# Edges grouped once by blocks of 125 source nodes, and a pair stage that runs over the groups, in a four-layer GNN kernel on one core

## The chip, the core and the metric

The kernel runs on one core of one Trainium2 chip. The core has five engines with queues of their own: PE (matmuls, with its weight loads shown as PEld), DVE (vector), ACT (activation), POOL (which here issues every gather and scatter by index) and SP (which issues the plain transfers). They meet at semaphores. The metric is the device time of one execution in microseconds. The kernel before took 9865.27 us, the median of three runs (9864.77 to 9870.56).

## What is computed

A graph of 3125 nodes with 64 channels and 103,125 edges, sorted by destination, passes through four residual layers. `h` is a layer norm and relu of `x` ahead of each.

```
h = relu(layernorm(x)); x = x + gatv2(gelu(gatv2(h, 4 heads)), 1 head)
h = relu(layernorm(x)); x = x + relation attention(h, src, dst, edge_type)
h = relu(layernorm(x)); x = x + two weighted neighbour averages(h, edge_weight)
h = relu(layernorm(x)); x = x + pairs(h, src, dst, basis)
...
def pairs(p, idx_i, idx_j, basis):        # idx_i = src, idx_j = dst
    p1 = tanh(p @ pp_W + pp_b)
    h = concat([p1[idx_i], p1[idx_j]]) @ pi_W1 + pi_b1
    h = (h @ pi_W2).reshape(-1, 64, 8)
    i1 = einsum('ecb,eb->ec', h, basis)   # basis: 8 numbers of the edge
    i2 = tanh(i1 @ ii_W + ii_b)
    return p.at[idx_i].add(i2)
```

The change leaves all of this as it is. The first three layers sum over the destination, by which the edges are sorted. The pair layer sums over the source, by which they are not.

## The kernel before

The edges are cut into 825 tiles of 125 (`ET`), and five tiles (`BT`) make a block: 165 blocks, in rings of five (`RING`) buffers. `ring_blocks` writes the first and the last ring out and loops over those between. Five passes over the edges run one after the other: `edge_pass` for gat1 (four heads, rows of 260 numbers), gat2, the relation layer (rel), gcn0 and gcn1, and then `pair_pass`. Every stage ends in a barrier over all engines, so a stage's time adds to the next one's. A program is written for two widths of the window of destinations (`NARROW`, `FULL`) and chosen at run time by `span`; these inputs take the narrow one.

In `edge_pass` SP loads per block the source indices, then what the attention passes need (L681 to L700). In gcn0 it issues after the fifth block's indices five stores of zeros into the five copies of `sums` (L704, L705). POOL gathers the source rows, five per block (L717), and reuses a slot of the ring when PE has summed it up (`agg_done`). PE, DVE and ACT turn the rows into messages and sum them by destination.

`pair_tables` makes two tables per node: `pair_rows` with the source half of the first product, stored in bf16 parts that add up to fp32 (512 bytes a row), and `pair_win` with the destination half already expanded to 512 columns. `pair_pass` then runs per tile: POOL gathers the source rows (L1303); PE turns them (L1341), expands them with `w_stack` in three bf16 products of 512 columns (L1358) and adds the destination window in a fourth (L1360); DVE multiplies the 64 x 8 result by the edge's basis (L1470) and sums over the eight (L1476); ACT takes the tanh. To sum by source, DVE builds for each block a matrix of equal sources (L1441) and from it which edge is the first of its source in the tile (L1450, L1454, L1457, L1465); PE sums equal sources by that matrix (L1369), ACT copies the sums out (L1402), and POOL adds them to one of five DRAM copies by a scatter that accumulates (L1314), so that no two transfers in flight write to one copy. Edges that are not the first of their source go to spare rows. `finish_pairs` loads the five copies and adds them to `x` (L1506, L1515).

## Time and profile before

| what | value |
| --- | --- |
| median of three runs | 9865.27 us |
| lowest and highest run | 9864.77, 9870.56 us |
| span of the profiled execution | 9866.0 us |
| gat1 pass, from its first gather to its last sum | 230 to 1906 us |
| gat2 pass | 2001 to 3370 us |
| relation pass | 3487 to 4715 us |
| gcn0 and gcn1 passes | 4770 to 5840, 5840 to 6891 us |
| tables of the pair layer | 6924 to 7097 us |
| pair pass | 7097 to 9800 us |
| loading and adding the five copies, output | 9800 to 9866 us |

A page of the profile gives each engine's busy time over the span. That is a mean over stages with different limits, so the rows further down cut the span at the stages. A row of a group of instructions gives its count, its busy time, the mean of one and the idle time just before it with what ended it. A row of a table by stretch gives the stretch and its length, for each engine the busy time and, in brackets, the instructions, then the granted clock, the busy share of the DMA engines and their GB/s. A timeline row gives the start, the time taken, the instruction and, in brackets, how long the engine stood idle before it and what released it. TensorE's granted clock is 1.00 at 2.4 GHz and 0.50 at 1.2 GHz.

### The profile page before, as it was taken

What the parts mean: (1) busy time and instruction counts of PE and PEld (TensorE: products, weight loads), DVE (VectorE), ACT (ScalarE), POOL (GpSimd) and SP (SyncE); (2) the same over time, 40 slices, a digit from 0 to 9 for tenths busy, and PEclk for the clock granted to TensorE, in tenths of its full rate; (3) what the DMA queues carried; (4) which work ended last, traced back from release to release, by engine and by line L of the source; (5) the groups of instructions that cost most, each with busy time, mean ns of one, the idle gap of its engine ahead of it and who ended that gap; (6) DMA issues with size and microseconds to landing.
All of it is one profiled execution on the core that took longest, in us unless ns stands there. A gap on an engine that the chain in (4) does not pass through costs nothing. (4 is left out here: it accounts for less than half of the span.)

```text
span 9866.0 us, 155530 instructions
## 1 busy us (share of the span) xinstructions
PE 6017.6 (61%) x35874; PEld 4078.1 (41%) x35874; DVE 5015.6 (51%) x11498; ACT 1940.9 (20%) x7316; POOL 6362.7 (64%) x5791
## 2 busy tenths in 40 slices
PE   2999999879999857777212121212555555555553
PEld 1777777645555534444211111111233333333332
DVE  2666666656666557777211111111366666666664
ACT  1322222234444311111000000000222222222221
POOL 0544444255565467777577767776188888888885
PEclk7999999855555555555555555555577677777776
DMA  2333333222222122222111111111244444444443
GB/s 70 87 83 85 84 84 85 51 40 37 36 37 36 25 38 39 39 39 39 39 27 27 27 27 27 27 27 25 73 64 64 65 65 64 64 64 64 65 65 53
DMA packets 738211, 507.05 MB, mean 51 GB/s; under 512 B 503822, under 2 KB 623999, under 8 KB 738115
## 3 DMA queue, kind: packets, MB, share of 16 engines
q0 software_dynamic: 290400, 301.12, 18.9%
q1 hardware_dynamic: 446611, 204.49, 8.8%
q8 instruction: 36, 0.59, 0.0%
q10 hardware_dynamic: 1104, 0.36, 0.0%
q14 instruction: 60, 0.49, 0.0%
HBM read 447.39 MB, written 57.66 MB: 51 GB/s over the span
## 5 line engine op out<-in xcount | busy, mean ns | idle before, releaser
L717 POOL DMA_INDIRECT gat_src_rows<-gat_rows,gat_idx x1650 | 1639.1, 993 | 1536.9 <-PE gat_ps_agg L789 956.6
L717 POOL DMA_INDIRECT gcn_src_rows<-gcn_rows,gcn_idx x1650 | 1558.8, 945 | 610.9 <-issue 499.1
L1314 POOL DMA_INDIRECT sums<-pairs_out,pairs_to_rows x825 | 1349.4, 1636 | 260.8 <-issue 234.7
L789 PE MATMUL gcn_ps_agg<-gcn_weighted,gcn_src_rows 125*64 125x32 f32 x3300 | 412.1, 293 | 1726.1 <-DMA gcn_src_rows<-gcn_rows,gcn_idx 1726.1
L717 POOL DMA_INDIRECT rel_src_rows<-att_rows,rel_idx x825 | 977.0, 1184 | 310.5 <-issue 243.2
L789 PEld LDWEIGHTS gcn_ps_agg<-gcn_weighted,gcn_src_rows 125*64 125x64 f32 x3300 | 377.0, 223 | 1761.2 <-issue 1603.7
L1470 DVE TENSOR_TENSOR pairs_prod<-pairs_ps_full,pairs_basis 125x512 f32<-125x512 f32 x825 | 566.8, 687 | 968.8 <-PE pairs_ps_full L1360 967.9
L1358 PE MATMUL pairs_ps_full<-w_stack,pairs_hid 128*125 128x512 bf16 x2475 | 980.7, 521 | 60.4 <-DVE pairs_prod L1470 60.0
L745 PE MATMUL gat_ps_e<-gat_pos,att 128*4 128x125 f32 (+1 forms) x4950 | 966.1, 310 | 73.0 <-ACT gat_pos L869 54.2
L1303 POOL DMA_INDIRECT pairs_src_rows<-pair_rows,pairs_idx x825 | 830.9, 1007 | 254.3 <-issue 221.3
L912 DVE TENSOR_TENSOR acc<-acc,gcn_ps_agg 64x32 f32 x330 | 59.3, 180 | 1759.5 <-PE gcn_ps_agg L789 1759.5
L1341 PE MATMUL pairs_ps_turn<-identb,pairs_src_rows 125*128 125x125 bf16 x1650 | 290.5, 271 | 1015.6 <-DMA pairs_src_rows<-pair_rows,pairs_idx 1015.6
L1007 DVE TENSOR_TENSOR_SCAN gat_fore<-gat_reset,gat_carry,gat_logit 4x625 f32<-4x625 bf16 (+1 forms) x328 | 494.6, 1508 | 740.0 <-ACT gat_logit L857 613.9
L765 PE MATMUL gat_ps_m<-ident,gat_src_rows 125*128 125x125 f32 (+1 forms) x2475 | 749.9, 351 | 131.0 <-DVE gat_spread L937 81.1
L1341 PEld LDWEIGHTS pairs_ps_turn<-identb,pairs_src_rows 125*128 125x128 bf16 x1650 | 206.7, 152 | 1039.7 <-issue 914.7
L1476 DVE TENSOR_REDUCE pairs_i<-pairs_prod 125x64 f32<-125x576 f32 x825 | 621.3, 753 | 28.4
L789 PE MATMUL gat_ps_agg<-gat_weighted,gat_src_rows 125*128 125x64 f32 (+1 forms) x4950 | 628.1, 287 | 5.2 <-DVE gat_weighted L928 5.2
L1391 ACT COPY pairs_hid<-pairs_ps_turn 128x250 bf16<-128x250 bf16 x825 | 306.2, 371 | 1625.6 <-PE pairs_ps_full L1360 1221.3
L789 PEld LDWEIGHTS gat_ps_agg<-gat_weighted,gat_src_rows 125*128 125x128 f32 (+1 forms) x4950 | 583.4, 206 | 10.9 <-DVE gat_weighted L928 5.6
L765 PEld LDWEIGHTS gat_ps_m<-ident,gat_src_rows 125*128 125x128 f32 (+1 forms) x2475 | 392.7, 159 | 467.6 <-issue 241.2
L768 PE MATMUL gat_ps_m<-gat_spread,gat_windows 96*128 96x125 bf16 (+1 forms) x2475 | 572.9, 251 | 0.0
L1369 PEld LDWEIGHTS pairs_ps_sum<-pairs_i,pairs_same 125*125 125x125 f32 x1650 | 398.4, 249 | 376.1 <-issue 306.3
(210 smaller groups left out, 11110.9 us busy)
## 6 DMA issues: line engine op xcount, KB each, us to landing
pairs_src_b<-in_src SPq DMA_DIRECT2D x165, 305.2 KB
gat_rel_b<-rel_row SPq DMA_DIRECT2D x330, 117.2 KB
gat_src_rows<-gat_rows,gat_idx POOLq DMA_INDIRECT x1650
gcn_src_rows<-gcn_rows,gcn_idx POOLq DMA_INDIRECT x1650
rel_rel_b<-rel_row SPq DMA_DIRECT2D x165, 117.2 KB
pairs_rel_b<-rel_row SPq DMA_DIRECT2D x165, 117.2 KB
pairs_windows<-pair_win SPq DMA_DIRECT2D x165, 96.0 KB, 2.3
rel_src_rows<-att_rows,rel_idx POOLq DMA_INDIRECT x825
```

Of the source, the lines that this page charges most:

```text
L717: pool.indirect_dma_start(src_rows[:, s, j, :], None, ps_.rows, bass.IndirectOffsetOnAxis(ap=idx[:, s, j:j + 1], axis=0)).then_inc(gathere ...
L745: mm = pe.matmul(to, ps_.relu[:, c, :] if many else ps_.relu[:, :], pos[:, j % 2, c, :], start=(not many), stop=(c == CH - 1))
L765: pe.matmul(to, src_rows[0:ET, s, j, ps_.chunks[c][0]:ps_.chunks[c][0] + CW], core.ident[0:ET, 0:ET], start=True, stop=False, is_transpose ...
L768: mm = pe.matmul(to, windows[:, s % XR, j // G, w, c * CW:(c + 1) * CW], spread[:, s, j * ET:(j + 1) * ET], start=False, stop=(w == NPART ...
L789: mm = pe.matmul(to, left(j), right(j), start=(j == tiles[0]), stop=(j == tiles[-1]))
L1007: v.tensor_tensor_scan(fore[:, :], reset[:, s % XR, 0:BE], logit[:, s, :], carry[:, (s - 1) % RING:(s - 1) % RING + 1] if inner or k > 0 e ...
L1303: pool.indirect_dma_start(src_rows[:, s, j, :], None, core.pair_rows, bass.IndirectOffsetOnAxis(ap=idx[:, s, j:j + 1], axis=0)).then_inc(g ...
L1314: pool.indirect_dma_start(core.sums[c], bass.IndirectOffsetOnAxis(ap=to_rows[:, s, j:j + 1], axis=0), out[:, c, :], None, bounds_check=NP ...
L1341: mm = pe.transpose(turn_ps[j % 2][:, h, 0:ET], src_rows[0:ET, s, j, h * P:(h + 1) * P], core.identb[0:ET, 0:ET])
L1358: pe.matmul(to, hid[:, j % 2, h, :], core.w_stack[:, i, :], start=(i == 0), stop=False)
L1470: v.tensor_tensor(prod[:, j % 2, :, 0:NBASIS], full[j % 2].rearrange("e (c b) -> e c b", b=NBASIS), basis[:, s, j, :].unsqueeze(1).to_broa ...
L1476: v.tensor_reduce(i1[:, j % 2, :], prod[:, j % 2, :, :], AX_X, ALU.add).then_inc(i1_done, 1)
```

## The change

A new stage, `sort_edges`, follows `prepare`. It puts every edge into one of 25 groups (`NB`) by its source node divided by 125. DVE compares the group numbers with each of the 25, PE counts edges per group and tile column, DVE sums the counts up, and PE and DVE work out each edge's place: its group's start plus its rank. A group has room for 34 tiles of 128 slots (`CT`, `SLOT`, `CAP` = 4352); if one needs more, `span` is raised and the wide program runs. The records (`meta`: eight basis numbers, source within the group, destination, two weights; 48 bytes) go to DRAM in the old order, `sorted` is filled with empty records, and the places are stored.

The gat1 pass then moves the records of three tiles of each block and the gat2 pass those of the other two: SP loads records and places of the block, and POOL writes each record to its place with a scatter of 125 rows after the block's five gathers. In gcn0 the five stores of zeros give way to one transfer, which reads the source column of all 108,800 sorted records, 4 bytes from each 48, into `sorted_rel`. `sorted_tables` turns that column into rows in DRAM (`sorted_src`) and makes the two halves of the first product, the source half as windows (`pair_u`) and the destination half as rows of 256 bytes (`pair_v`).

`sorted_pairs` takes the place of `pair_pass` and `finish_pairs`. Per group SP loads the 4352 records, the source row spread over 125 partitions and the group's 125 rows of `pair_u`, into one of two buffers, for a later group when all products of the group two back are done. POOL only gathers destination rows. Four tiles make a turn (`GROUPS`, nine in a group of nodes, the last with two). PE transposes the gathered rows in fp32 and adds the source half by three bf16 products with the matrix `from_src`; ACT copies the result; PE expands each tile with `w_basis` in fp32; DVE multiplies and sums as before; ACT takes one tanh per turn; and PE adds up the group's sums in one PSUM bank, by the matrix `to_src` that DVE builds once per turn. The 125 sums of a group go straight into `x`.

```
+NB = 25
+CT = 34
+SLOT = 128
+CAP = CT * SLOT
+MW = 12
...
+GROUPS = [(g, min(g + 4, CT)) for g in range(0, CT, 4)]
...
+def sort_edges(core):
...
+                sp.dma_start(basis[:, :, :].rearrange("p t b -> p (t b)"), a["basis_t"]).then_inc(loaded, 16)
+                sp.wait_ge(padded, 2)
+                sp.dma_start(core.sorted.rearrange("(b p r) c -> p b (r c)", p=P, r=CT),
+                             pad[:, :, :].rearrange("p r c -> p (r c)").unsqueeze(1).to_broadcast([P, NB, CT * MW])
+                             ).then_inc(stored, 16)
+                sp.wait_ge(meta_done, 5)
+                sp.dma_start(core.meta_rows, meta[:, :, :].rearrange("p t c -> p (t c)")).then_inc(stored, 16)
+                sp.wait_ge(placed, 1)
+                sp.dma_start(core.place_rows, place_i[:, :]).then_inc(stored, 16)
...
+                    pe.wait_ge(in_done, c + 1)
+                    for h, (lo, hi) in enumerate(HALVES):
+                        mm = pe.matmul(count_ps[h][0:NB, 0:hi - lo], pick[:, NB - 1 - c:2 * NB - 1 - c], is_in[:, c, lo:hi],
...
+                        to = rank_ps[c % 2][h][0:ET, 0:hi - lo]
+                        pe.matmul(to, tri[:, :], is_in[:, c, lo:hi], start=True, stop=False)
+                        pe.matmul(to, one, base_hi[:, lo:hi], start=False, stop=False)
+                        mm = pe.matmul(to, one, base_lo[:, lo:hi], start=False, stop=True)
...
+                for c in range(NB):
+                    v.tensor_scalar(is_in[:, c, :], group_b[:, :], float(c), None, ALU.is_equal).then_inc(in_done, 1)
...
+                    for h, (lo, hi) in enumerate(HALVES):
+                        v.scalar_tensor_tensor(to[:, lo:hi], rank_ps[c % 2][h][0:ET, 0:hi - lo], float(CAP * c),
+                                               is_in[:, c, lo:hi], ALU.add, ALU.mult).then_inc(taken, 1)
...
+                        v.tensor_tensor(place[:, :], place[:, :], part[:, c % 2, :], ALU.add).then_inc(added, 1)
...
-def edge_pass(core, ps_, win, acc, den, side=()):
...
+                    if moved:
+                        wait(sp, moved_out[s], moved_before + q * (16 * MB), met=idx_in[s])
+                        sp.dma_start(meta[:, s, :, :].rearrange("p t c -> p (t c)"),
+                                     core.meta_rows[:, bass.ds(k * (BT * MW) + lo * MW, MB * MW)]).then_inc(meta_in[s], 16)
+                        sp.dma_start(place[:, s, :], core.place_rows[:, bass.ds(k * BT + lo, MB)]).then_inc(meta_in[s], 16)
...
-                        for to, of in side:
-                            sp.dma_start(to, of).then_inc(side_done, 16)
+                        with nc.allow_non_contiguous_dma(reason="one column of the sorted rows"):
+                            for to, of in side:
+                                sp.dma_start(to, of).then_inc(side_done, 16)
...
+                        wait(pool, meta_in[s], q * 32 + 32, met=idx_in[s])
+                        for j in range(MB):
+                            pool.indirect_dma_start(core.sorted,
+                                                    bass.IndirectOffsetOnAxis(ap=place[:, s, j:j + 1], axis=0),
+                                                    meta[:, s, j, :], None, bounds_check=NB * CAP - 1, oob_is_err=True
+                                                    ).then_inc(moved_out[s], 16)
...
+def sorted_tables(core, h_t):
...
+                        pe.matmul(ps[i % 2][:, 0:hi - lo], core.w_pp[:, :], h_t[:, lo:hi], start=True, stop=True
...
+                        pe.transpose(turn_ps[i % 2][0:hi - lo, 0:SLOT], core.sorted_rel[:, lo:hi], core.ident[:, :]
...
+                        sp.dma_start(core.sorted_src[lo * SLOT:hi * SLOT].rearrange("(t e) -> t e", e=SLOT),
+                                     row[0:hi - lo, i, :]).then_inc(stored, 16)
...
+        node_tables(core, "sorted_uv", lambda c, t: p1[:, t * ET:(t + 1) * ET],
+                    [[core.w_pair[:, 0, :]], [core.w_pair[:, 1, :]]], core.b_pair[0:1, :], D, [(1, 0, D, 0)], (0, 0, D),
+                    lambda pool, row: None,
+                    lambda row, part: [(node_rows(core.pair_v, (0, D)), row[:, :, :])] + window_stores(core.pair_u, part))
...
+def sorted_pairs(core):
...
+                    if not isinstance(k, int) or k > 1:
+                        met(sp, prod_done, (k - 1) * CT, bias_in, 16)
+                        met(sp, to_src_done, (k - 1) * NG, bias_in, 16)
+                        met(sp, spread_done, k - 1, bias_in, 16)
+                        met(sp, hid_made, (k - 1) * NG, bias_in, 16)
+                    rows = core.sorted.rearrange("(b t p) c -> b p t c", p=SLOT, t=CT)
+                    sp.dma_start(meta[:, s, :, :], rows[bass.ds(k, 1), :, :, :].rearrange("b p t c -> p (b t) c")
+                                 ).then_inc(group_in[s], 16)
+                    sp.dma_start(src_row[:, s, :], as_row(core.sorted_src)[:, bass.ds(k * CAP, CAP)].to_broadcast([ET, CAP])
+                                 ).then_inc(group_in[s], 16)
+                    sp.dma_start(u[:, s, :, :], core.pair_u[bass.ds(k * ET, ET), :, :]).then_inc(group_in[s], 16)
...
+                        for t in range(lo, hi):
+                            pool.indirect_dma_start(v_rows[:, s, t, :], None, core.pair_v,
+                                                    bass.IndirectOffsetOnAxis(ap=idx[:, s, t:t + 1], axis=0)
+                                                    ).then_inc(gathered[s][g], 16)
...
+                def first_half(k, s, q, g):
...
+                    for t in range(lo, hi):
+                        pe.matmul(to[:, (t - lo) * SLOT:(t - lo + 1) * SLOT], v_rows[:, s, t, :], core.ident[:, :],
+                                  start=(t == lo), stop=False, is_transpose=True, skip_group_check=True)
+                    for i in range(PARTS):
+                        mm = pe.matmul(to[:, 0:(hi - lo) * SLOT], u[:, s, i, :], from_src[:, s, lo * SLOT:hi * SLOT],
+                                       start=False, stop=(i == PARTS - 1), skip_group_check=True)
...
+                def expand(k, s, g):
...
+                    for t in range(lo, hi):
+                        if not isinstance(k, int) or k * CT + t - (FB - 1) > 0:
+                            pe.wait_ge(prod_done, k * CT + t - (FB - 1))
+                        pe.matmul(full[turn(s, t)][:, :], hid[:, slot2(s, g), (t - lo) * SLOT:(t - lo + 1) * SLOT],
+                                  core.w_basis[:, :], start=True, stop=True).then_inc(full_done, 1)
...
+                def sums(k, s, g):
...
+                    pe.wait_ge(to_src_done, k * NG + g + 1)
+                    pe.wait_ge(i2_done, k * NG + g + 1)
...
+                    for t in range(lo, hi):
+                        mm = pe.matmul(sum_ps[s], to_src[:, g % SR, t - lo, :], i2[:, slot2(s, g), t - lo, :],
+                                       start=(t == 0), stop=(t == CT - 1))
...
+                def body(k, s, q):
+                    for g in range(NG):
+                        first_half(k, s, q, g)
+                        at = before(k, s, g, 1)
+                        if at:
+                            expand(*at)
+                        at = before(k, s, g, 2)
+                        if at:
+                            sums(*at)
...
+                    act.copy(hid[:, slot2(s, g), 0:(hi - lo) * SLOT], hid_ps[slot2(s, g)][:, 0:(hi - lo) * SLOT]
...
+                    act.activation(i2[:, slot2(s, g), 0:hi - lo, :], i1[:, slot2(s, g), 0:hi - lo, :], ACT.Tanh
...
+                def edges(k, s, q):
+                    v.wait_ge(group_in[s], q * 48 + 48)
+                    if not isinstance(k, int) or k > 1:
+                        v.wait_ge(hid_made, (k - 1) * NG)
+                    v.tensor_copy(idx[:, s, :], meta[:, s, :, META_DST]).then_inc(idx_done, 1)
+                    v.tensor_scalar(from_src[:, s, :], src_row[:, s, :], core.iota_col[0:ET, 0:1], None, ALU.is_equal
...
+                def back(k, s, g):
...
+                        v.wait_ge(sum_done, k * NG + g - (SR - 1))
+                    v.tensor_tensor(to_src[:, g % SR, 0:hi - lo, :],
+                                    core.iota_row[:, 0:ET].unsqueeze(1).to_broadcast([P, hi - lo, ET]),
+                                    meta[:, s, lo:hi, META_SRC:META_SRC + 1].to_broadcast([P, hi - lo, ET]),
+                                    ALU.is_equal).then_inc(to_src_done, 1)
...
+                def basis_sums(k, s, g, t):
...
+                    v.wait_ge(full_done, k * CT + t + 1)
...
+                    v.tensor_tensor(prod[:, t % 2, :, 0:NBASIS],
+                                    full[turn(s, t)].rearrange("e (c b) -> e c b", b=NBASIS),
+                                    meta[:, s, t, 0:NBASIS].unsqueeze(1).to_broadcast([P, D, NBASIS]),
+                                    ALU.mult).then_inc(prod_done, 1)
+                    v.wait_ge(prod_done, k * CT + t + 1)
...
+                    v.tensor_reduce(i1[:, slot2(s, g), t - lo, :], prod[:, t % 2, :, :], AX_X, ALU.add).then_inc(i1_done, 1)
...
+                def add_sums(k, s):
+                    v.wait_ge(sum_done, (k + 1) * NG)
+                    to = core.x[:, bass.ds(k, 1), :].rearrange("p a c -> p (a c)")
+                    v.tensor_tensor(to, to, sum_ps[s], ALU.add).then_inc(added, 1)
...
+                def body(k, s, q):
+                    for g, (lo, hi) in enumerate(GROUPS):
+                        back(k, s, g)
+                        for t in range(lo, hi):
+                            basis_sums(k, s, g, t)
+                        if g == 1 and (not isinstance(k, int) or k < NB - 1):
+                            edges(k + 1, 1 - s, q + s)
+                        if g == 3 and (not isinstance(k, int) or k > 0):
+                            add_sums(k - 1, 1 - s)
...
+                                 ((0, P), (P, 2 * P))), win, acc, den, moved=(0, 3) if win == NARROW else None)
...
+        edge_pass(core, Pass("gat2", core.gat2_rows, D + 2, 1, core.att2, core.gat2_win), win, acc, None,
+                  moved=(3, BT) if win == NARROW else None)
...
+                    sides = [(core.sorted_rel[:, :].unsqueeze(2),
+                              core.sorted.rearrange("(t p) c -> p t c", p=SLOT)[:, :, META_SRC:META_SRC + 1])]
+                edge_pass(core, Pass(f"gcn{i}", core.gcn_rows[i], D), win, acc, None, sides if i == 0 else ())
...
+        if win == NARROW:
+            sorted_tables(core, h_t)
+        else:
+            pair_tables(core, win, h_t)
+    if win == NARROW:
+        sorted_pairs(core)
+    else:
+        pair_pass(core, win)
+        finish_pairs(core, win)
...
+        sort_edges(core)
```

On POOL, in the gat1 pass before: the five gathers of each block.

```order
L717 DMA gat_src_rows<-gat_rows,gat_idx 128x260 x5
L596 REGISTER_ALU
L717 DMA gat_src_rows<-gat_rows,gat_idx 128x260 x5
L596 REGISTER_ALU
L717 DMA gat_src_rows<-gat_rows,gat_idx 128x260 x5
```

On POOL, at the same place now (`sorted` is the target of the scatter, `gat_meta` its rows, `gat_place` its indices).

```order
L896 DMA gat_src_rows<-gat_rows,gat_idx 128x260 x5
L902 DMA sorted<-gat_meta,gat_place 108800x12 x3
L761 REGISTER_ALU
L896 DMA gat_src_rows<-gat_rows,gat_idx 128x260 x5
L902 DMA sorted<-gat_meta,gat_place 108800x12 x3
```

Three scatters now stand between the last gather of a block and the first of the next.

On PE, in the middle of the pair pass before: one tile after the other.

```order
L1341 MATMUL pairs_ps_turn<-identb,pairs_src_rows 128x125 x2
L1358 MATMUL pairs_ps_full<-w_stack,pairs_hid 125x512 x3
L1360 MATMUL pairs_ps_full<-pairs_windows,pairs_spread 125x512
L1369 MATMUL pairs_ps_sum<-pairs_i,pairs_same 125x64
L1341 MATMUL pairs_ps_turn<-identb,pairs_src_rows 128x125 x2
L1358 MATMUL pairs_ps_full<-w_stack,pairs_hid 125x512 x3
```

On PE, in the middle of a group of the pair stage now.

```order
L1873 MATMUL pairs_s_ps_hid<-ident,pairs_s_v_rows 64x128 x4
L1876 MATMUL pairs_s_ps_hid<-pairs_s_from_src,pairs_s_u 64x512 x3
L1886 MATMUL pairs_s_ps_full<-w_basis,pairs_s_hid 128x512 x4
L1896 MATMUL pairs_s_ps_sum<-pairs_s_i,pairs_s_to_src 125x64 x4
L1873 MATMUL pairs_s_ps_hid<-ident,pairs_s_v_rows 64x128 x4
L1876 MATMUL pairs_s_ps_hid<-pairs_s_from_src,pairs_s_u 64x512 x3
```

Four bf16 products per tile became one fp32 expansion and three products per four tiles, and the order repeats every four tiles.

On DVE, in the first group of the pair stage now, at the end of its second turn.

```order
L1966 TENSOR_TENSOR pairs_s_prod<-pairs_s_ps_full,pairs_s_meta 128x64x8
L1973 TENSOR_REDUCE pairs_s_i<-pairs_s_prod 128x64
L1948 CAST pairs_s_idx<-pairs_s_meta 128x34
L1949 TENSOR_SCALAR pairs_s_from_src<-pairs_s_src_row,iota_col 125x4352
L1956 TENSOR_TENSOR pairs_s_to_src<-iota_row,pairs_s_meta 128x500
```

The indices and the source matrix of the next group (L1948, L1949) stand after eight tiles of this one, and all later tiles stand behind their wait for the loads.

## Rows read from the trace of the kernel before

**Rows 1.** Busy time of each engine, share of the span, instructions (the page).

```profile
PE 6017.6 (61%) x35874; PEld 4078.1 (41%) x35874; DVE 5015.6 (51%) x11498; ACT 1940.9 (20%) x7316; POOL 6362.7 (64%) x5791
```

**Rows 2.** Table by stage: engines in the order PE, PEld, DVE, ACT, POOL.

```profile
230.00:1906.00 1676.00, 1639.61 (x14685) 1222.67 (x14685) 1093.48 (x2805) 491.91 (x1486) 808.04 (x825) 0.99 0.33 83
2001.00:3370.00 1369.00, 1287.46 (x5997) 728.72 (x5998) 875.14 (x2102) 608.54 (x2281) 831.11 (x825) 0.50 0.21 37
6924.00:7097.00 173.00, 94.00 (x178) 42.16 (x178) 41.66 (x100) 45.89 (x115) 3.07 (x2) 0.51 0.25 69
7097.00:9800.00 2703.00, 1512.92 (x6600) 986.94 (x6600) 1631.92 (x2972) 549.57 (x2475) 2180.59 (x1651) 0.70 0.41 64
9800.00:9866.00 66.00, 0.00 (x0) 0.00 (x0) 10.95 (x6) 0.00 (x0) 0.00 (x0) 0.50 0.33 74
```

**Rows 3.** Groups of POOL's gathers and scatters (the page).

```profile
L717 POOL DMA_INDIRECT gat_src_rows<-gat_rows,gat_idx x1650 | 1639.1, 993 | 1536.9 <-PE gat_ps_agg L789 956.6
...
L1314 POOL DMA_INDIRECT sums<-pairs_out,pairs_to_rows x825 | 1349.4, 1636 | 260.8 <-issue 234.7
...
L1303 POOL DMA_INDIRECT pairs_src_rows<-pair_rows,pairs_idx x825 | 830.9, 1007 | 254.3 <-issue 221.3
```

**Rows 4.** Timeline of POOL, first gather of a block in gat1 and in gat2.

```profile
1008.43 0.94 POOL L717 DMA_INDIRECT gat_src_rows<-gat_rows,gat_idx  x1 [3.57 <-PE gat_ps_agg L789]
...
2501.19 0.97 POOL L717 DMA_INDIRECT gat_src_rows<-gat_rows,gat_idx  x1 [2.08 <-PE gat_ps_agg L789]
```

**Rows 5.** Timeline of DVE in the pair pass.

```profile
8526.23 0.69 DVE L1470 TENSOR_TENSOR pairs_prod<-pairs_ps_full,pairs_basis 125x512 f32<-125x512 f32 x1 [0.34 <-PE pairs_ps_full L1360]
8526.96 0.75 DVE L1476 TENSOR_REDUCE pairs_i<-pairs_prod 125x64 f32<-125x576 f32 x1
8527.63 0.80 DVE L1441 TENSOR_TENSOR pairs_same<-pairs_src_b,pairs_idx 125x625 f32<-125x625 int32 x1
```

**Rows 6.** Table by stretch, columns as in rows 2.

```profile
6924.00:6926.00 2.00, 1.18 (x3) 0.45 (x4) 0.00 (x0) 1.22 (x1) 0.00 (x0) 1.00 0.00 0
6926.00:6928.00 2.00, 2.00 (x4) 0.51 (x3) 0.00 (x0) 1.41 (x3) 0.00 (x0) 0.59 0.00 0
7000.00:7020.00 20.00, 20.00 (x24) 5.40 (x22) 14.82 (x24) 12.97 (x24) 0.00 (x0) 0.50 0.18 61
7040.00:7060.00 20.00, 0.00 (x0) 0.00 (x0) 0.00 (x0) 0.00 (x0) 0.00 (x0) 0.50 0.34 121
```

**Rows 7.** Timeline of PE: norm5, first table product, pair pass, a sum of gat1.

```profile
6917.87 5.40 PE L471 MATMUL norm_ps_tp<-ident,h 125*64 125x125 f32 x25 [21.28 <-DVE h L451]
6924.82 9.32 PE L1184 MATMUL pair_ps_p<-h_t,w_pp 64*64 64x500 f32 x14 [1.55 <-PEq L92]
...
8502.21 0.39 PE L1341 MATMUL pairs_ps_turn<-identb,pairs_src_rows 125*128 125x125 bf16 x2 [5.32 <-DMA pairs_src_rows<-pair_rows,pairs_idx]
8502.43 1.51 PE L1358 MATMUL pairs_ps_full<-w_stack,pairs_hid 128*125 128x512 bf16 x3
...
8507.14 0.81 PE L1358 MATMUL pairs_ps_full<-w_stack,pairs_hid 128*125 128x512 bf16 x3
...
1004.82 1.44 PE L789 MATMUL gat_ps_agg<-gat_weighted,gat_src_rows 125*128 125x64 f32 x11
```

**Rows 8.** SP's zero stores; the gather behind them; stores and loads, min/median/max ns.

```profile
4770.77 40.32 SPq L705 DMA_DIRECT2D sums<-zeros  x5
...
4823.63 0.94 POOL L717 DMA_INDIRECT gcn_src_rows<-gcn_rows,gcn_idx  x1 [22.24 <-DMA gcn_idx<-in_src_t]
...
L556 SPq DMA_DIRECT2D pair_rows<-pair_u_part x12: 252/2034/2576, 6957.9 to 6982.4; - x12
...
L1506 SPq DMA_DIRECT2D last_got<-sums x5: 311/8761/8837, 9800.1 to 9826.7; - x5
```

**Rows 9.** Timeline of DVE in the first stage.

```profile
34.07 0.64 DVE L228 TENSOR_SCALAR prep_reset_n<-prep_reset_n 55x1875 bf16<-55x1875 bf16 x1
...
35.99 1.02 DVE L237 TENSOR_TENSOR relw<-relw,prep_term 125x825 f32<-125x825 f32 x1
```

312 lines of the change are left out of this document (305 added, 7 removed).

## The prediction

> **What bounds the kernel now.** I read the busy times of the whole run first [rows 1]. POOL leads with 6362.7 us, PE has 6017.6, yet neither fills the span of 9866.0, so the limit changes from stage to stage. The table by stage says where [rows 2]. In the gat1 pass PE works 1639.61 of 1676 us at a granted clock of 0.99 (the 2.4 GHz level), and POOL only 808.04: PE sets the pace. In gat2 PE is at 0.50 (1.2 GHz) and still busiest, 1287.46 of 1369. In the pair pass POOL is busy 2180.59 us of 2703 while DVE has 1631.92 and PE 1512.92.
>
> That POOL sum has two instructions per tile, a gather of 1007 ns and an accumulating scatter of 1636 ns [rows 3]. Between two POOL transfers lie about 0.30 us of issue. 825 x (1.007 + 1.636 + 0.60) = 2675 us: the pass is POOL-bound to within 28 us. After it come five loads and adds and the output store, 66 us [rows 2]. The two gat passes show how much room POOL has there: in each block its first gather waits 3.57 us (gat1) or 2.08 us (gat2) for PE to free the slot [rows 4].
>
> **The change, part by part**, against the profiled span 9866.0 (the median of the runs is 9865.27, the same for this purpose).
>
> *Sorting stage, all new, nothing beside it.* It loads 4.1 MB and stores 5.2 MB of padding and 5.0 MB of records on one queue. At the 121 GB/s of the store stretch at 7040 [rows 6] that is 118 us, and 0.4 MB of places at the end 3 more. The arithmetic runs beside it: 25 comparisons of 825 bf16 values (0.64 us for 1875, so 0.28 each, 7 us) and 25 rounds that go over 825 values twice at about 1.02 us, 51 us [rows 9], after a load of 34 us: about 100. **+121**, between 110 and 150.
>
> *Three scatters per block in gat1, two in gat2, on POOL behind the gathers.* No row shows a plain scatter of 48 B rows. From below: a gather of the gat passes, 993 ns; from above: the accumulating scatter, 1636 ns, which also writes by index under a bounds check but adds as well [rows 3]. I take 1.2, because the add is missing and the check and the direction are not. With 0.30 issue each costs 1.5. gat1: five gathers are 808.04/165 + 5 x 0.30 = 6.40 us per block; with three scatters 10.90. PE needs 1639.61/165 = 9.94, so POOL becomes the limit: 165 x 10.90 and some 24 outside the blocks = 1822, **+147** (at 0.99: +43; at 1.636: +363). gat2: 831.11/165 + 1.50 = 6.54, with two scatters 9.54, where the stage now takes 1369/165 = 8.30: **+200** (+137 to +345). The wait that the change adds (POOL for the records) has the next block's gathers queued behind it, but the loads run blocks ahead. What hid under POOL's waits of 3.57 and 2.08 us is therefore used up; beyond that every 0.1 us of a scatter costs 82 us over 825.
>
> *The side transfer of the gcn0 pass.* Now five zero stores take 40.32 us on SP's queue, the index loads stand behind them, and POOL waits 22.24 us once [rows 8]. The change puts one transfer of 4-byte pieces there, 128 x 850 = 108,800. Pieces of 128 B went at 2034 ns for 1000 (pair_rows), pieces of 256 B at 8761 ns for 3125 (last_got) [rows 8], so 2.03 to 2.80 ns each: 221 to 305 us if the piece counts. If bytes count it is 4 us. I take the row nearest in size, 221: **+181**, from -37 to +265. All of it falls on POOL's gathers, which have only the first blocks' indices ahead. The Trainium skill (DMA: Bandwidth & Descriptors, Rules for kernel authors) says that a strided last dimension lowers to one descriptor per element; no row of this trace has such a transfer. By that rule the sum is the one I take, and without it some 217 us lower.
>
> *Pair tables.* Of 173 us, the half that ends with pair_rows stays in a like form (until 6985, 61 us), the window table of 512 columns goes: **-112**.
>
> *Pair pass and its finish*, now 7097 to 9853.8, 2757 us. POOL keeps one gather per tile: 34 x 1.3 = 44 us per group of 125 nodes. DVE per tile: product and reduce start 1.40 us apart from the next (8526.23 to 8527.63) [rows 5], so 34 x 1.40 = 47.6; nine comparisons of up to 500 columns at 0.80 per 625, 5; idx and from_src, 0.16 + 4352 x 0.64/1875 = 1.65 [rows 5, 9]. Together 54.0 us per group of 34 tiles; the old same, earlier and seen work goes.
>
> PE per group depends on the clock. Products of 64 rows by 512 fp32 columns, the form of the new expansion, ran 12 (24 records) in 20.00 us at 0.50 [rows 6]: 1.67 us each, 56.7 for 34. Three bf16 products of 512 took 1.51 us low and 0.81 full [rows 7]; 25.5 of them are 12.8 or 6.9. A fp32 transpose: 25 in 5.40 us low, 34 are 7.3. The sums: 11 records at full in 1.44, two each, 0.26; 8.9 for 34, twice that low. So **47.8 us at 2.4 GHz and 94.5 at 1.2 GHz**, around DVE's 54.0: the clock decides which engine is the limit. The rows point both ways. 25 transposes of 125 rows, back to back, took the clock to 1.00 by 6924. The 64-row products that followed saw it fall to 0.59 over the next two microseconds, and 20.00 us of such products without a gap left it at 0.50 [rows 6, 7]. In the pair pass a wait of 5.32 us ends in low products (1.51) which five microseconds later are full (0.81) [rows 7]. The new order mixes both kinds in each turn of four tiles: four transposes, three 125-row products, four 64-row ones, four sums.
>
> A stall lowers it again in every group: loads for the next group are issued when the products of the previous one are done, and DVE asks for them eight tiles later, 12.4 us. 4352 pieces of 48 B take 9 to 12 us at the prices above, the broadcast of 125 x 8.7 KB 9 at 121 GB/s, with landing about 21 in a row, 14 if they overlap: a stall of 2 to 9 us; I take 6. After it I take two turns at the low clock, each 94.5/8.5 - 54.0/8.5 = 4.8 us dearer, less what four banks hold ready: 8. So 54.0 + 6 + 8 = 68 per group, 25 groups 1700, start and tail 28: 1728 instead of 2757, **-1029**. Without stall or low turns: 1378.
>
> Sum: 121 + 147 + 200 + 181 - 112 - 1029 = -492, that is **9374 us**.
>
> **Rivals.**
> *Full clock and hidden loads.* The mixed turns hold the clock and the loads overlap: 54.0 per group, pass 1378, 350 less: 9024. For it: the pair pass, with PE busy 56% of the time, still has a mean clock of 0.70 [rows 2]. Against: the group loads are as long as computed, and low restarts are in the trace [rows 7]. The Trainium skill (TensorE: Matmul & The Clock Gate, What's actually happening) says that activity releases the throttle, which by itself gives this rival. The row at 7000, busy 20.00 of 20.00 at 0.50, does not agree that a busy PE is enough, so its chance stays at a fifth.
> *The scatter costs what L1314 costs*, 1.636: +363 and +345 instead of 347, total 9735. For: the only write by index in the trace is that dear [rows 3]. Against: the add.
> *Slower than before: the clock stays at 1.2 GHz through the pair pass*, because 56.7 of its 94.5 us are the products that stayed low at 7000. PE is the limit: 25 x 94.5 + 28 = 2390, 662 above my pass: 10036. The point from which it decides is a pass of 2220 us, 87.7 per group; then the other parts have eaten the gain. Against it: about 38 us of each group are products and transposes of full height.
> *The change doesn't do what it says.* A source group with more than 4352 edges would send all passes down the wide path. Counted from the inputs the largest has 4276, so 1 in 100.
>
> **How the numbers follow.** Forecast 9374, own range 9150 to 9600: 0.42. Full clock: 0.20. Dear scatter: 0.20. Low clock: 0.17. Wide path: 0.01. This kernel can tell about 0.2% (20 us) from nothing. Faster: 0.42 + 0.20, 0.17 of the dear scatter (the rest for scatters above 1.8), and 0.02 of the low clock, if scatters are cheap: 0.81. Same: 0.02 + 0.03 = 0.05. Slower: 0.14, nearly all the low clock. For 8 in 10 the range runs from 8930, a little under the full-clock case, to 10060, a little over the low-clock case; outside lie full clock with a cheap side transfer as well (0.07), low clock with dear scatters (0.08) and the wide path.
>
> **What the changed profile would show.** A plain scatter near 1.2 us in POOL's groups, and gat1's PE waiting for gathers instead of POOL for PE; a single POOL wait near 200 us in gcn0; in the pair stage about 68 us from one group's idx to the next, DVE waiting once per group for the loads, and a mean granted clock between 0.6 and 0.85. A mean of 0.5 there makes the third rival, 1.0 the first. I am wrong if one scatter lies outside 1.0 to 1.64, if the side transfer is short, or if DVE per tile, now on 128 rows, is not 1.40.

## The result and the profile after

The changed kernel takes 9510.42 us (median of four runs, 9498.46 to 9523.84), the kernel before 9867.92 beside it. The ratio is 0.9638 (95%: 0.9624 to 0.9651). The profiled execution took 9507.12 us and has a span of 9505.3, 360.7 less than before. The forecast was 9374, 492 less, so it was right on the side and inside its own range, and 131 us too fast. The stages say where.

The first fence is the page after, busy times of the engines [rows 1]; the second the table by stage [rows 2], in the order sorting, gat1, gat2, gcn0 with gcn1, pair tables, pair stage; the third the same table of the kernel before for three stretches cut in the same way (gat2 to its last sum, gcn0 with gcn1, pair pass with its finish). The columns are stretch and length, busy time of PE, PEld, DVE, ACT and POOL, granted clock (0.50 is 1.2 GHz, 1.00 is 2.4 GHz), DMA share and GB/s.

```profile
PE 6365.8 (67%) x34393; PEld 3958.5 (42%) x34393; DVE 4769.4 (50%) x10601; ACT 1580.6 (17%) x5264; POOL 6267.6 (66%) x5816
```

```profile
50.00:184.00 134.00, 82.59 (x201) 28.64 (x201) 71.65 (x122) 11.51 (x5) 0.59 (x2) 0.70 0.29 110
364.00:2399.00 2035.00, 1821.38 (x14685) 1295.04 (x14685) 1089.57 (x2806) 493.12 (x1486) 1608.04 (x1320) 0.88 0.34 72
...
2496.00:4163.00 1667.00, 1315.68 (x6105) 743.15 (x6105) 911.46 (x2145) 614.55 (x2311) 1301.01 (x1154) 0.50 0.23 33
5534.00:7667.00 2133.00, 417.14 (x3325) 382.03 (x3325) 280.07 (x999) 0.00 (x0) 1557.71 (x1650) 0.50 0.21 26
7706.00:7778.00 72.00, 52.34 (x170) 38.33 (x168) 11.14 (x57) 16.12 (x82) 0.42 (x1) 0.50 0.22 32
7778.00:9488.00 1710.00, 1632.46 (x4925) 770.31 (x4925) 1337.52 (x2003) 207.26 (x450) 821.43 (x850) 0.76 0.18 36
```

```profile
2002.00:3396.00 1394.00, 1309.04 (x6105) 743.04 (x6105) 889.83 (x2146) 616.37 (x2311) 830.72 (x825) 0.50 0.21 36
4770.00:6888.00 2118.00, 417.55 (x3325) 382.33 (x3325) 280.04 (x1000) 0.00 (x0) 1558.85 (x1650) 0.50 0.16 28
7097.00:9854.00 2757.00, 1512.92 (x6600) 986.94 (x6600) 1642.87 (x2978) 549.57 (x2475) 2180.59 (x1651) 0.70 0.41 64
```

Set against the sum of the prediction:

| term | predicted | measured | off by |
|---|---|---|---|
| sorting stage | +121 | +134 | +13 |
| scatters in gat1 | +147 | 2035 - 1676 = +359 | +212 |
| scatters in gat2 | +200 | 1667 - 1394 = +273 | +73 |
| side transfer in gcn0 | +181 | 2133 - 2118 = +15 | -166 |
| pair tables | -112 | 72 - 173 = -101 | +11 |
| pair stage | -1029 | 1710 - 2757 = -1047 | -18 |
| the rest | 0 | +6 | +6 |
| sum | -492 | -361 | +131 |

Three terms carry the error, and one of them has the other sign. In both gat passes POOL, not PE, now sets the pace: in gat1 1608.04 us of transfers and 1320 issues of 0.30 us make 2004 of 2035 us.

The pair stage came out within 18 us. Its groups of nodes, by DVE's timeline from one idx to the next, look like this in the middle of the stage:

```profile
8372.93 0.18 DVE L1948 CAST pairs_s_idx<-pairs_s_meta 128x34 int32<-128x34 f32 x1
...
8441.16 0.18 DVE L1948 CAST pairs_s_idx<-pairs_s_meta 128x34 int32<-128x34 f32 x1
```

That is 68.2 us, and 68 was forecast. Over the 23 whole groups the mean is 67.8 (61 to 79). But the 68 is made otherwise than I put it. The groups of lines of the stage (busy, mean ns, idle before with its releasers) give DVE's wait for loads in all 25 groups together:

```profile
L1948 DVE CAST pairs_s_idx<-pairs_s_meta 128x34 int32<-128x34 f32 x25 | 4.7, 188 | 13.9 <-DMA pairs_s_u<-pair_u 13.9
```

13.9 us over 25 groups is 0.6 per group, where I had 6; DVE waited 3 times, not once per group. The difference went into turns at the low clock. PE's timeline shows the eight expansion records of one turn (two per tile) with its sums, once at each clock:

```profile
8404.37 3.70 PE L1886 MATMUL pairs_s_ps_full<-w_basis,pairs_s_hid 64*128 64x512 f32 x8
8408.00 1.08 PE L1896 MATMUL pairs_s_ps_sum<-pairs_s_i,pairs_s_to_src 128*125 128x64 f32 x8
...
8443.80 7.19 PE L1886 MATMUL pairs_s_ps_full<-w_basis,pairs_s_hid 64*128 64x512 f32 x8
8450.92 1.94 PE L1896 MATMUL pairs_s_ps_sum<-pairs_s_i,pairs_s_to_src 128*125 128x64 f32 x8
```

And the table around the fall of the clock (columns as above):

```profile
8410.00:8415.00 5.00, 5.00 (x22) 2.52 (x21) 4.81 (x8) 0.64 (x2) 3.78 (x5) 1.00 0.12 28
8415.00:8420.00 5.00, 3.11 (x13) 1.42 (x11) 4.77 (x9) 0.99 (x2) 1.59 (x2) 1.00 0.09 20
8420.00:8425.00 5.00, 5.00 (x16) 2.27 (x15) 2.17 (x4) 0.79 (x2) 0.00 (x0) 0.60 0.59 42
...
8421.00:8455.00 34.00, 34.00 (x68) 14.73 (x66) 21.69 (x32) 2.58 (x6) 9.72 (x11) 0.50 0.23 49
8455.00:8460.00 5.00, 5.00 (x21) 2.68 (x20) 3.58 (x6) 0.90 (x2) 3.78 (x5) 0.99 0.12 26
```

At full clock PE idles in places (3.11 of 5 us) and DVE is full (4.81). Then the clock falls to 0.50 and PE is busy without a gap, 34.00 of 34.00 us, until 8455: the turns at 1.2 GHz are PE-bound, the others DVE-bound. The fall comes after PE's one longer wait in the group, 1.89 us for the tanh of the last, short turn (two tiles):

```profile
8419.39 1.06 PE L1896 MATMUL pairs_s_ps_sum<-pairs_s_i,pairs_s_to_src 128*125 128x64 f32 x8 [1.89 <-ACT pairs_s_i L1929]
```

A mean of 0.76 between the two levels means 52 of 100 us at 2.4 GHz. What lowers the clock is the first question for the chip: theory A, the 64-row expansion products themselves; theory B, the wait of the short turn; theory C, the group loads. The second is why the scatter terms were 285 us too small, the third why the side transfer cost so little.

### The profile page after: what moved, and what is told of

Read it like the earlier page. It is cut to its first block and busy times, and to the rows that moved or that the text cites. A ratio compares the mean times of both kernels' runs of the same rounds, so it can differ in the third digit from the quotient of the medians.

```text
span 9505.3 us, 138647 instructions
## 1 busy us (share of the span) xinstructions
PE 6365.8 (67%) x34393; PEld 3958.5 (42%) x34393; DVE 4769.4 (50%) x10601; ACT 1580.6 (17%) x5264; POOL 6267.6 (66%) x5816
## 5 line engine op out<-in xcount | busy, mean ns | idle before, releaser
L896 POOL DMA_INDIRECT gat_src_rows<-gat_rows,gat_idx x1650 | 1774.6, 1076 | 674.7 <-issue 501.6
L1856 POOL DMA_INDIRECT pairs_s_v_rows<-pair_v,pairs_s_idx x850 | 821.4, 966 | 882.8 <-DVE pairs_s_idx L1948 631.1
L902 POOL DMA_INDIRECT sorted<-gat_meta,gat_place x825 | 1135.9, 1377 | 251.4 <-issue 250.8
L1886 PE MATMUL pairs_s_ps_full<-w_basis,pairs_s_hid 64*128 64x512 f32 x1700 | 1024.4, 750 | 7.4 <-DVE pairs_s_prod L1966 7.3
L1966 DVE TENSOR_TENSOR pairs_s_prod<-pairs_s_ps_full,pairs_s_meta 128x512 f32<-128x512 f32 x850 | 581.3, 684 | 279.1 <-PE pairs_s_ps_full L1886 275.4
L1973 DVE TENSOR_REDUCE pairs_s_i<-pairs_s_prod 128x64 f32<-128x576 f32 x850 | 640.0, 753 | 43.3
L1886 PEld LDWEIGHTS pairs_s_ps_full<-w_basis,pairs_s_hid 64*128 64x128 f32 x1700 | 368.4, 230 | 546.5 <-issue 464.6
L1054 ACT ACTIVATE gat_pos<-gat_ps_m 128x250 f32<-128x250 f32 x825 | 308.9, 379 | 1462.1 <-PE gat_ps_m L957 1461.9
L934 PEld LDWEIGHTS gat_ps_e<-gat_pos,att 128*4 128x4 f32 (+1 forms) x4950 | 355.1, 89 | 397.0 <-ACT gat_pos L1058 195.9
L1203 DVE TENSOR_TENSOR_SCAN gat_top<-gat_reset,gat_fore 4x625 f32<-4x625 bf16 (+1 forms) x330 | 474.3, 1437 | 0.0
```

Of the source, the lines that this page charges most:

```text
L896: pool.indirect_dma_start(src_rows[:, s, j, :], None, ps_.rows, bass.IndirectOffsetOnAxis(ap=idx[:, s, j:j + 1], axis=0)).then_inc(gathere ...
L902: pool.indirect_dma_start(core.sorted, bass.IndirectOffsetOnAxis(ap=place[:, s, j:j + 1], axis=0), meta[:, s, j, :], None, bounds_check=NB ...
L934: mm = pe.matmul(to, ps_.relu[:, c, :] if many else ps_.relu[:, :], pos[:, j % 2, c, :], start=(not many), stop=(c == CH - 1))
L1203: v.tensor_tensor_scan(top[:, ::-1], reset[:, s % XR, BE:0:-1], fore[:, ::-1], -BIG, ALU.add, ALU.max).then_inc(top_done, 1)
L1856: pool.indirect_dma_start(v_rows[:, s, t, :], None, core.pair_v, bass.IndirectOffsetOnAxis(ap=idx[:, s, t:t + 1], axis=0)).then_inc(gather ...
L1886: pe.matmul(full[turn(s, t)][:, :], hid[:, slot2(s, g), (t - lo) * SLOT:(t - lo + 1) * SLOT], core.w_basis[:, :], start=True, stop=True).t ...
```

## The experiments: the clock of the pair stage

**e1, no short turn.** The 34 tiles of a group are cut into seven turns of four and two of three.

```
-GROUPS = [(g, min(g + 4, CT)) for g in range(0, CT, 4)]
+GROUPS = [(g, g + 4) for g in range(0, 28, 4)] + [(28, 31), (31, 34)]
```

> The 34 tiles of a group are cut into seven turns of four and two of three, instead of eight of four and one of two. Theory A (the low clock comes from the 64-row expansion products, and any wait of PE lets it fall): the 1.89 us wait at the short turn goes, but the group's loads and the 1.4 us that DVE spends on the next group's source matrix still make PE wait once per group; the pair stage stays within 5% of 1710 us, clock 0.70 to 0.82. Theory B (the short turn alone drops the clock): the stage falls to 54 us per group, about 1400 us, clock over 0.9, and the whole to about 9200. Theory C (the group's loads set the time): no change at all.

9604.98 us, ratio 0.9721 (0.9693 to 0.975): slower than the changed kernel. PE's waits in the stage (us in all, times, longest), first in the changed kernel, then with the edit:

```profile
PE pairs_s_ps_sum L1896 <- ACT pairs_s_i L1929: 38.5, 27, 2.0
PE pairs_s_ps_full L1886 <- DVE pairs_s_prod L1966: 7.3, 24, 1.0
```

```profile
PE pairs_s_ps_full L1886 <- DVE pairs_s_prod L1966: 20.1, 29, 2.8
PE pairs_s_ps_sum L1896 <- DVE pairs_s_to_src L1956: 13.3, 22, 1.4
PE pairs_s_ps_sum L1896 <- ACT pairs_s_i L1929: 1.2, 3, 0.8
```

The waits for ACT were 38.5 us and are 1.2, and yet the stage is 1825 us long at a clock of 0.70. The wait of the short turn alone is not the cause: B falls. Whether waits take part is not settled by this run, for PE's waits for DVE have grown in their place. DVE's wait for the loads rose to 28.4 us, too little to make C the cause.

**e2, the group's edge loads one turn later**, when their buffers have been free for longer and DVE still has seven turns ahead.

```
-                        if g == 1 and (not isinstance(k, int) or k < NB - 1):
+                        if g == 2 and (not isinstance(k, int) or k < NB - 1):
```

> DVE takes the next group's indices and source matrix after the third turn instead of the second, so it asks for the loads 6 us later; the short turn stays. Theory C (DVE waits for the loads, 2 to 9 us per group): the stage gains up to that, 50 to 200 us. Theory A: in the trace after, DVE waits for loads 13.9 us in all, so nothing is gained there; the stage stays at 1650 to 1760 us and the clock near 0.75. Theory B: no change.

9477.89 us (0.9593, 0.9558 to 0.9627), stage 1673, clock 0.78, waits for loads 10.2 instead of 13.9 us. Hardly more than the same stage differs between kernels that leave it alone (1690 to 1776, below), so C explains little at best.

**e3, both.** The edits of e1 and e2 together.

> Both edits. Theory A: no long wait of PE is left but the 1.4 us of the source matrix; the clock stays up for most turns, 0.8 to 0.95, and the stage takes 1450 to 1600 us, the whole 9250 to 9400. Theory B: like the even turns alone. Theory C: like the later request alone.

9510.07 us (0.9625, 0.9547 to 0.9703), stage 1756, clock 0.73. PE waits 5.1 us for ACT and 27.6 for DVE in the whole stage, DVE 10.1 for loads. That is less waiting than in the changed kernel, and the clock is no better. Theory A's numbers for this run, a clock of 0.8 to 0.95 and a stage of 1450 to 1600 us, were missed.

**e4, expansion products of 128 rows.** The 64 rows of `hid` and of the weights are filled up to 128 with zeros; the result is the same, the number of products, their columns and their order too.

```
-        hid = st.sb("hid", [D, 2, 4 * SLOT])
+        hid = st.sb("hid", [P, 2, 4 * SLOT])
+        w_tall = st.sb("w_tall", [P, DB])
...
-                                  core.w_basis[:, :], start=True, stop=True).then_inc(full_done, 1)
+                                  w_tall[:, :], start=True, stop=True).then_inc(full_done, 1)
...
+                v.memset(hid[D:P, :, :], 0.0).then_inc(bias_set, 1)
+                v.memset(w_tall[D:P, :], 0.0).then_inc(bias_set, 1)
+                v.tensor_copy(w_tall[0:D, :], core.w_basis[:, :]).then_inc(bias_set, 1)
```

> The expansion's operands are made 128 rows high, the lower 64 rows zero on both sides, so each product has the same columns and the same result and nothing else moves. Theory A: the clock does not fall between turns and rises again after each wait within a turn; mean clock over 0.9, stage 1400 to 1500 us (54 us of DVE per group and what it waits for the loads), the whole 9200 to 9300. Theories B and C: the waits are all still there, so the stage stays at about 1710 us.

9253.35 us, ratio 0.9365 (0.9338 to 0.9392), 257 less than the changed kernel. The table over its pair stage:

```profile
7774.00:9233.00 1459.00, 1317.07 (x4925) 629.64 (x4925) 1321.57 (x2006) 213.69 (x450) 814.39 (x850) 0.97 0.20 43
```

251 us shorter, with the same 4925 products at a clock of 0.97. And its waits are longer than in the changed kernel, not shorter:

```profile
PE pairs_s_ps_sum L1897 <- ACT pairs_s_i L1930: 63.4, 75, 3.0
```

The clock still falls at the short turn. Here PE waits 2.03 us for ACT, where the changed kernel's wait was 1.89; the wait in PE's timeline, and the table of the stretches behind it:

```profile
8427.63 1.90 PE L1897 MATMUL pairs_s_ps_sum<-pairs_s_i,pairs_s_to_src 128*125 128x64 f32 x8 [2.03 <-ACT pairs_s_i L1930]
```

```profile
8430.00:8435.00 5.00, 5.00 (x10) 1.84 (x9) 1.80 (x4) 0.79 (x2) 1.26 (x2) 0.55 0.91 56
8435.00:8440.00 5.00, 5.00 (x20) 2.49 (x19) 4.89 (x8) 0.81 (x2) 0.00 (x0) 1.00 0.30 104
```

By 8435 it is back, where the changed kernel stayed low for 34 us. Counted in the granted clock of the traces, without the last 10 us of the stage: in the changed kernel it falls 22 times, 16 times at a wait of PE of 0.75 us or more, and is low for 35 us each time in the mean, 775 us in all. In e3 it falls 18 times, 8 times at such a wait, and is low for 898 us. In e4 it falls 14 times, each time at such a wait, and is back within 7 us, 61 us in all.

So theory A holds in the part on the rows: after a like wait the clock stays low with 64 rows and comes back with 128, and e4 changes nothing else in these products. Its part on the waits holds in half: a wait stands at all falls of e4 and at most of the changed kernel's, but in e3 10 of 18 came without one of that length. The eight records of a turn took 3.86 us at full clock, 3.70 with 64 rows, so the zeros cost little by themselves.

**e8, e4 and the later loads of e2.**

> The 128-row operands together with the later request for the next group. With the clock up, DVE waited 29 us in all for the loads and spent 57 us per group; asking 6 us later takes these 29 us away, the stage falls from 1459 to about 1430 and the whole to about 9225. If the loads were not waited for in earnest, nothing changes.

9234.52 us (0.9358, 0.9331 to 0.9386), stage 1429, clock 0.98; DVE's wait for loads falls from 29.0 us (e4) to 9.4. Now that DVE sets the pace, the loads are worth what is seen of them. A whole group takes 56.0 us on average from idx to idx; 54.0 was the prediction's sum of DVE's instructions.

## The experiments: the scatters

The page after has the two groups of POOL's transfers in the gat passes [rows 3]:

```profile
L896 POOL DMA_INDIRECT gat_src_rows<-gat_rows,gat_idx x1650 | 1774.6, 1076 | 674.7 <-issue 501.6
...
L902 POOL DMA_INDIRECT sorted<-gat_meta,gat_place x825 | 1135.9, 1377 | 251.4 <-issue 250.8
```

The scatter has a mean of 1377 ns, but the view of its tile gives another middle (min/median/max):

```profile
L902 POOL DMA_INDIRECT sorted<-gat_meta,gat_place x825: 1202/1237/2224, 370.9 to 4147.2; - x165
```

And the gather, which the change leaves alone, went from 993 to 1076. Some transfers are stretched. POOL's timeline and DVE's (start, duration) show which:

```profile
1001.38 1.82 POOL L896 DMA_INDIRECT gat_src_rows<-gat_rows,gat_idx  x1 [0.30 <-issue]
1003.50 1.24 POOL L896 DMA_INDIRECT gat_src_rows<-gat_rows,gat_idx  x1 [0.30 <-issue]
1005.05 1.24 POOL L902 DMA_INDIRECT sorted<-gat_meta,gat_place  x1 [0.30 <-issue]
...
1014.90 1.88 POOL L896 DMA_INDIRECT gat_src_rows<-gat_rows,gat_idx  x1 [0.30 <-issue]
```

```profile
1000.93 1.51 DVE L1196 TENSOR_TENSOR_SCAN gat_fore<-gat_reset,gat_carry,gat_logit 4x625 f32<-4x625 bf16 x1 [3.26 <-ACT gat_logit L1046]
...
1002.55 1.44 DVE L1203 TENSOR_TENSOR_SCAN gat_top<-gat_reset,gat_fore 4x625 f32<-4x625 bf16 x1
...
1014.51 1.51 DVE L1196 TENSOR_TENSOR_SCAN gat_fore<-gat_reset,gat_carry,gat_logit 4x625 f32<-4x625 bf16 x1 [6.08 <-ACT gat_logit L1046]
```

The gather at 1001.38 starts within the scan that ends at 1002.44 and is done at 1003.20, 0.76 us after it; the one at 1003.50 within the scan that ends at 1003.99 and is done 0.75 after that; the one at 1014.90 falls to the scan until 1016.02 and is done 0.76 after. Counted over both passes, the 357 gathers that start within a scan have a mean of 1.45 us, the other 1293 of 0.97; the 306 such scatters 1.52, ending 1.05 us after the scan in the median, the other 519 1.29. The transfer waits for the scan; the scans are not lengthened, all 660 took 1.44 to 1.57 us. Scans are not alone in this: 53 scatters that start within L1126 (`gat_spread`) have a mean of 1.68, and 42 within L1117 (`gat_weighted`) 1.40.

The same scans ran in the kernel before. Its timelines, DVE first:

```profile
1004.58 1.51 DVE L1007 TENSOR_TENSOR_SCAN gat_fore<-gat_reset,gat_carry,gat_logit 4x625 f32<-4x625 bf16 x1 [2.10 <-ACT gat_logit L857]
...
1006.19 1.44 DVE L1014 TENSOR_TENSOR_SCAN gat_top<-gat_reset,gat_fore 4x625 f32<-4x625 bf16 x1
```

```profile
1003.92 0.94 POOL L717 DMA_INDIRECT gat_src_rows<-gat_rows,gat_idx  x1 [0.30 <-issue]
```

POOL finished a gather at 1004.86 and then stood until 1008.43 [rows 4]. But for the first 0.28 us both scans lie in that wait. The 3.57 us that I counted as room were the time in which the scans disturbed nobody: in gat1 4 of 825 gathers started within a scan before and 191 do after. In gat2 170 did already, with a mean of 1.04 us, and 166 do after, with 1.28. The Trainium skill (SBUF — State Buffer, Who interferes with whom) states that a DVE instruction with two inputs in SBUF contends with a GpSimd instruction that reads SBUF; the scan has two such inputs, and the lengthened transfers agree.

The kernel before had shown it where POOL has no such wait, in the relation pass. Its page:

```profile
L717 POOL DMA_INDIRECT rel_src_rows<-att_rows,rel_idx x825 | 977.0, 1184 | 310.5 <-issue 243.2
```

326 of these 825 gathers start within a scan and take 1.52 us in the mean, the others 0.96. The prediction does not use this row.

**e5, scatters without the bounds check.**

```
-                                                    meta[:, s, j, :], None, bounds_check=NB * CAP - 1, oob_is_err=True
-                                                    ).then_inc(moved_out[s], 16)
+                                                    meta[:, s, j, :], None).then_inc(moved_out[s], 16)
```

> The record scatters carry no bounds check. If the check is what lifts a scatter (1.20 us at the least) over a gather (0.94), each of the 825 falls by about 0.25: POOL per block 0.75 us less in gat1 and 0.5 in gat2, some 200 us in all, so about 9300. If writing by index is what costs, nothing changes: 9510 within 20.

9481.51 us (0.9609, 0.9581 to 0.9637). The scatter went from 1377 to 1346 ns, 0.03 us by 825: 26 us at most. gat1 took 2027 and gat2 1669 us, against 2035 and 1667; most of the 29 us by which the whole lies under the changed kernel is in the pair stage (1690 us), which the edit leaves alone. The check is not what made it dear.

**e6, no scatters.** The records are loaded and not moved, and what waited for the scatters no longer does.

```
-                        for j in range(MB):
-                            pool.indirect_dma_start(core.sorted,
-                                                    bass.IndirectOffsetOnAxis(ap=place[:, s, j:j + 1], axis=0),
...
+                        pass
```

> The record scatters are left out (the records are loaded but not moved, so the pair stage reads the empty ones and its result is not the sum over edges). If the scatters on POOL are all that lengthens the two gat passes, gat1 returns from 2035 to about 1676 us and gat2 from 1667 to about 1394, POOL waits for PE again, the gathers go back from 1.12 to 0.98 us in gat1, its clock from 0.88 to 0.99, and the whole is near 8880. If the loads of records and places cost as well, part of the 632 us stays.

gat1 takes 1677 us and gat2 1394, the same as before the change, with gathers of 982 and 1005 ns and gat1's clock at 0.99. POOL waits for PE as it did:

```profile
L896 POOL DMA_INDIRECT gat_src_rows<-gat_rows,gat_idx x1650 | 1639.2, 993 | 1536.8 <-PE gat_ps_agg L971 957.5
```

So the scatters cost 358 + 273 = 631 us, all of it, and the loads of records and places cost nothing. The whole is 9069.72 us (0.9191, 0.9165 to 0.9218), not the 9510 - 631 = 8879 that this would give: the pair stage, which then reads empty records whose indices are all the same, takes 1907 us; why is not shown. What this run tells is in the two passes.

**e7, short scans.** In the two gat passes the scans and the subtraction behind them work on 25 of 625 columns, and ACT's exponential takes its input times 1e-6.

```
-                    v.tensor_tensor_scan(fore[:, :], reset[:, s % XR, 0:BE], logit[:, s, :],
+                    few = 25 if gat else BE
+                    v.tensor_tensor_scan(fore[:, 0:few], reset[:, s % XR, 0:few], logit[:, s, 0:few],
```

> In gat1 and gat2 the two running maxima of DVE and the subtraction behind them go over 25 of 625 columns (the softmax of these passes is wrong by that). Theory: a POOL transfer that starts while such a scan runs waits for its end, so gathers take 1.12 us where 0.98 was the mean in the pass before, and scatters 1.38 where 1.23 is the usual. Then gathers fall to about 0.97 and scatters to 1.25, gat1 to about 1860 us and gat2 to about 1590, the whole to about 9260. Rival: the transfers themselves slow each other, by records and rows at the same time; then gathers and scatters stay as long as they are, and the passes within 2%.

9208.65 us (0.9332, 0.927 to 0.9395). The groups of its page:

```profile
L896 POOL DMA_INDIRECT gat_src_rows<-gat_rows,gat_idx x1650 | 1584.5, 960 | 675.9 <-issue 501.9
...
L902 POOL DMA_INDIRECT sorted<-gat_meta,gat_place x825 | 1027.6, 1246 | 251.3 <-issue 249.8
```

Gathers fall from 1076 to 960 ns and scatters from 1377 to 1246, with nothing changed on POOL. gat1 takes 1839 us and gat2 1560, 196 and 107 less: about 303 of the scatters' 631 us are transfers stretched by the scans. POOL's busy time in these two groups fell by 190 + 108 = 298 us, nearly all of it. What is left is 163 and 166 us, 329 together; the prediction had 147 and 200, 347 together. (The subtraction got shorter as well, so a part of the 303 may be its own.)

## The experiments: the side transfer, and the best version

After has one wait for it in POOL's timeline of gcn0, where 200 us were forecast:

```profile
5603.47 0.94 POOL L896 DMA_INDIRECT gcn_src_rows<-gcn_rows,gcn_idx  x1 [38.53 <-DMA gcn_idx<-in_src_t]
```

The view of its tile gives the time that SP's queue took to issue the transfer, in ns, and the time from issue to landing, in us:

```profile
L884 SPq DMA_DIRECT2D sorted_rel<-sorted x1: 782/782/782, 5534.4 to 5534.4; - x1
...
DMA to landing us min/median/max: 68.0/68.0/68.0
```

68.0 us for 108,800 pieces of 4 bytes is 0.63 ns each. By the bytes, at the 121 GB/s of rows 6, it would have been 4 us.

**e10, 16 bytes from each record instead of 4**, the same number of pieces.

```
-                    sides = [(core.sorted_rel[:, :].unsqueeze(2),
-                              core.sorted.rearrange("(t p) c -> p t c", p=SLOT)[:, :, META_SRC:META_SRC + 1])]
+                    sides = [(core.sorted_rel[:, :, :],
+                              core.sorted.rearrange("(t p) c -> p t c", p=SLOT)[:, :, META_SRC:META_SRC + 4])]
```

> The transfer in gcn0 fetches four columns of every sorted record, 16 bytes in 108,800 pieces, instead of one of 4 bytes. It took 68.0 us from issue to landing. If the piece sets the time, it takes about 68 again and the whole stays at 9510; if bytes set it, four times as long, 270 us, POOL waits 240 instead of 38.5, and the whole is near 9710.

```profile
DMA to landing us min/median/max: 69.8/69.8/69.8
```

Four times the bytes, 1.8 us more: the number of pieces sets the time, and the price of a piece is 0.64 ns, not the 2.03 that I took from pieces of 128 bytes. The whole took 9550.92 us (0.968, 0.9655 to 0.9705), 40 more than the changed kernel. In the profiled execution it is 70 more, 66 of them in the pair stage at 1776 us and 0.73, which this edit does not touch.

**e9, the best of it.** e8, and the side transfer issued by ACT, which has nothing to do in gcn0, instead of SP.

```
-                    if isinstance(k, int) and k == RING - 1:
...
+                if side:
+                    with nc.allow_non_contiguous_dma(reason="one column of the sorted rows"):
+                        for to, of in side:
+                            act.dma_start(to, of).then_inc(side_done, 16)
+                    act.wait_ge(side_done, 16 * len(side))
```

> The 128-row operands and the later request as in the run before, and the column of sources is fetched on ACT's queue, which is idle in gcn0, instead of SP's. If the 38.5 us for which POOL waits in gcn0 are the index loads' place behind the 68 us of that transfer on one queue, most of them go: gcn0 some 20 to 38 us shorter, the whole 9196 to 9215 after 9234.5. If the pieces hold the index loads up at the transfer engines, whatever the queue, POOL waits about as long and the time stays at 9234 within 15.

9196.37 us (median of five, 9186.06 to 9207.55), ratio 0.932 (0.9307 to 0.9332): faster than both kernels, 314 us under the changed one. The transfer takes 71.9 us now, a little longer, but POOL's longest wait for an index in gcn0 is the one at the start of the stage, which the kernel had anyway; the 38.5 us are gone. POOL's waits there, before the edit (the changed kernel) and with it:

```profile
POOL gcn_src_rows L896 <- DMA gcn_idx<-in_src_t: 124.3, 3, 53.7
```

```profile
POOL gcn_src_rows L890 <- DMA gcn_idx<-in_src_t: 87.6, 9, 53.7
```

Of the 124.3 us 36.7 are gone. So what cost time was the place in SP's queue ahead of the index loads, not the load on the DMA engines.

## Why the prediction was right, and where it was wrong

- **The scatter's price was right; the time it hides in was not.** I took 1.2 us from between 1.0 and 1.64; undisturbed scatters have a median of 1.23 to 1.24, and e7 gives terms of 163 and 166 against 147 and 200. The step that failed is "five gathers are 808.04/165": I kept the gathers' duration of the kernel before, and gave the scatter a duration without neighbours. Both are stretched by DVE's scans, in gat1 because POOL has no wait left for the scans to fall into: five gathers by 5 x (1.124 - 0.979) = 0.73 us, three scatters by 3 x (1.375 - 1.2) = 0.53, together 1.26 us per block, 207 of the 212 us in gat1. In gat2 it is mostly the scatters, 0.46 us per block, 76 where 73 were off. The words "What hid under POOL's waits of 3.57 and 2.08 us is therefore used up" were right, and I did not look for what else lay in that wait. The rival with 1.636 per scatter is out; that its 708 us for both passes lie near the 632 measured is chance.
- **The side transfer: right rule, wrong price.** That pieces count was right (e10). The step that failed is "I take the row nearest in size, 221": the nearest rows were 32 and 64 times as large, and the piece costs 0.63 ns, not 2.03. Those rows [rows 8] are also times that SP's queue took to issue a transfer (SPq), not times from issue to landing; for the side transfer these are 0.78 and 68.0 us. With 68 us and blocks ahead, 38.5 are seen where 22.24 were [rows 8]. The prediction named a short side transfer as a sign that it is wrong, and here it was.
- **The sum is right in part by luck.** The errors of +285 and -166 cancel in part. Had the side transfer cost what was forecast, the kernel would have taken about 9670 us, outside the prediction's own range.
- **Pair stage: 1710 for 1728, by a split that was partly wrong.** DVE's 54.0 per group was right: 56.0 in e8, which has nearly nothing else. PE's two prices were right within 4%: in the timeline a turn follows the last after 5.85 us at full clock and 11.26 at the low one, for 34 tiles 49.7 and 95.7; and the clock does decide which engine is the limit. The stall for loads was 0.6 us, not 6. The price per piece was wrong there too: the 4352 records of a group's load went out within 2.6 us in the median group, 0.6 ns each, where I had 9 to 12. The turns at the low clock cost about 14 (the rest of 68.2), not 8. The step that failed is "After it I take two turns at the low clock": the clock falls mostly at the short turn's wait and not at the loads, and then stays low for 35 us, some three turns. e4 shows that the 64-row products keep it low. The row that said so was in my hands: 64-row products stayed at 0.50 with PE busy 20.00 of 20.00 [rows 6]. I used it for the price and the third rival, not as the mechanism of the forecast. That 6 and 8 add up to nearly what 0.6 and 14 do is luck.
- **The rival at full clock** (pass 1378) is nearly what the kernel does once the products are filled up to 128 rows: 1429 in e8. The Trainium skill (TensorE: Matmul & The Clock Gate, What's actually happening), by which activity releases the throttle, did not decide: PE was busy 34.00 of 34.00 us at 0.50. **The slower rival** (1.2 GHz throughout) did not come: the mean is 0.76, as between 0.6 and 0.85 foretold.
- **Sorting and tables** were 13 and 11 us off: 110 GB/s where I took 121, and 72 us of tables where I had 61.

Open: why the pair stage with the same code took between 1690 (e5) and 1776 us (e10), at clocks between 0.77 and 0.73; why e1's even turns made it still lower; why the clock sometimes falls without a longer wait of PE; and what held SP's queue for 2.03 ns a piece in the rows that I took as a price.

## What to carry to other kernels

An engine's wait is not free room until one has looked at what runs on the other engines during it: here 3.57 us of waiting in gat1 kept DVE's scans away from POOL's transfers, and in the two passes the stretching cost about 303 us beyond the added work. A price per piece belongs to its size and kind of transfer; where the nearest row is 32 times as large, keep the whole range, check that the row is a time to landing, and look at whose loads stand behind the transfer in its queue. Where a stage lives on matmuls with few rows, read the granted clock of such products in the trace before trusting their durations, and try the same products with the rows filled up.

## What the runs showed of the hardware

- Filling 64-row fp32 products up to 128 rows with zeros raised the pair stage's mean granted clock from 0.76 to 0.97 and took 251 of 1710 us, though PE waited more (63.4 us for ACT against 38.5). The clock falls at waits of PE of about 2 us in both; it was back within 7 us with 128 rows and low for 35 us in the mean with 64.
- A gather issued by POOL that starts within a DVE scan (1.51 and 1.44 us) ends about 0.76 us after the scan, a scatter 1.05: 1.45 us instead of 0.97 on average for a gather. The scan takes no longer for it.
- A transfer of 108,800 pieces took 68.0 us with 4 bytes a piece and 69.8 with 16.
- A plain scatter of 125 rows of 48 bytes took 1.24 us (median), 0.03 of it for the bounds check; the accumulating one of the kernel before 1.636 in the mean [rows 3].
